# ACT's copy of the next element's turned tokens, moved by one expert group

## The diff under test

ACT calls `ready_tokens` ahead of the fifth group's activations, where it did so ahead of the fourth's. The groups count from 0, so `u == 3 * nch` is the first unit of the fourth group. Each engine runs its instructions in program order; no instruction is added or taken away, and PE's, DVE's and GpSimd's programs stay as they were.

```diff
             def mixture(t, r, after):
                 groups, nch = expert_groups(t), MOE[t]["chunks"]
                 for u in range(len(groups) * nch):
-                    if after and u == 3 * nch:
+                    if after and u == 4 * nch:
                         ready_tokens(*after)
                     if after and t != "f1" and u == 5 * nch:
                         ready_router(*after)
```

## What the kernel has to compute

```python
def _L2_ffn_ref(x, W1, b1, W2, b2, gate_W, shared_W, shared_b, gamma, beta):
    flat = x.reshape(-1, d)
    probs = softmax(flat @ gate_W)
    topk_w, topk_idx = top_k(probs, 2)
    combine = ...                       # weights of two experts for each token, 0 elsewhere
    out = 0.5 * gelu(flat @ shared_W + shared_b)
    for e in range(8):
        h = gelu(flat @ W1[e] + b1[e])
        out = out + combine[:, e:e + 1] * (h @ W2[e] + b2[e])
    ...                                 # layer norm of out
x = x + _L0_xattn_ref(ctx_1024, _layernorm(x), ...)
x = x + _L0_ffn_ref(_layernorm(x), ...)   # f0: 9 experts, silu, gated
x = x + _L1_xattn_ref(_layernorm(x), ctx_1024, ...)
x = x + _L1_ffn_ref(_layernorm(x), ...)   # f1: 9 small experts
x = x + _L2_xattn_ref(ctx_1024, _layernorm(x), ...)
x = x + _L2_ffn_ref(_layernorm(x), ...)   # f2: 8 experts, hidden width 512
x = x + _L3_xattn_ref(_layernorm(x), ctx_1024, ...)
x = x + _L3_ffn_ref(_layernorm(x), ...)   # f3: 6 experts, hidden width 512
```

## Where the time went without the edit

| | |
|---|---|
| time, median of 3 | 1198.69 us |
| the profiled execution's own time | 1200.48 us |
| its span in the trace | 1198.6 us |
| granted TensorE clock, mean | 0.958 |
| PE busy | 1056.1 us (88%) |
| DVE busy | 772.6 us (64%) |
| ACT busy | 692.2 us (58%) |

### One profiled run, no edit

The page is one execution under the profiler, slowest core; times in us unless marked ns, Lnnn a source line. Parts: engine busy times, 40 slices in busy tenths (PEclk is TensorE's granted clock), DMA queues, the critical chain, the costliest instruction groups (busy, mean ns, idle before and its releaser), DMA issues. The chain is left out here.

```text
span 1198.6 us, 27359 instructions
## 1 busy us (share of the span) xinstructions
PE 1056.1 (88%) x10502; PEld 791.5 (66%) x10502; DVE 772.6 (64%) x2408; ACT 692.2 (58%) x1399; POOL 101.9 (9%) x177
## 2 busy tenths in 40 slices
PE   5989999998999999988888878789997888888998
PEld 2666577566757789965554556579986444556888
DVE  3686487478548756668999944544342899995322
ACT  1566367366547733358888934234443888885344
POOL 2000000000000010010100022111110111000000
PEclk9999999999999999998999987779998899998999
DMA  4600000000000000040000000000001200000000
GB/s 145 168 18 2 1 2 2 1 1 2 2 1 2 2 28 1 1 140 2 2 2 2 2 1 0 1 2 1 1 1 32 75 2 2 2 2 1 6 5 10
DMA packets 24576, 20.18 MB, mean 17 GB/s; under 512 B 5799, under 2 KB 20351, under 8 KB 24319
## 3 DMA queue, kind: packets, MB, share of 16 engines
q1 hardware_dynamic: 24446, 18.43, 5.2%
HBM read 17.90 MB, written 0.52 MB: 15 GB/s over the span
## 5 line engine op out<-in xcount | busy, mean ns | idle before, releaser
L1103 ACT ACTIVATE prob<-prob,negmax 128x512 f32<-128x512 f32 x256 | 171.8, 724 | 5.1 <-DVE negmax L1442 4.1
L943 PEld LDWEIGHTS ps<-big,keysT 128*128 128x128 f32 x1184 | 144.7, 192 | 6.9 <-DVE keysT L1677 3.1
L1363 DVE CUSTOM_DVE_ANT_0 prob<-ps,bias 128x768 f32<-128x768 f32 x128 | 121.2, 952 | 43.4 <-PE ps L662 43.2
L943 PE MATMUL ps<-big,keysT 128*128 128x128 f32 x1184 | 146.5, 275 | 1.5 <-DVE keysT L1677 1.4
L1442 DVE CUSTOM_DVE_ANT_0 prob<-ps,bias 128x512 f32<-128x512 f32 x192 | 124.7, 687 | 17.3 <-PE ps L747 15.4
L1235 ACT ACTIVATE keysT<-ps,bup_f 128x256 f32<-128x256 f32 x244 | 102.1, 479 | 55.6 <-PE ps L919 55.4
L1052 ACT ACTIVATE prob<-prob,negmax 128x768 f32<-128x768 f32 x128 | 120.0, 938 | 15.1 <-DVE negmax L1363 9.2
L919 PE MATMUL ps<-xnT,big 128*128 128x256 f32 x448 | 107.1, 384 | 5.9 <-ACT keysT L1235 5.9
L1687 DVE SCALAR_TENSOR_TENSOR X<-ps,comb,X 128x128 f32<-128x128 f32 x192 | 57.3, 344 | 78.5 <-PE ps L943 76.1
L662 PE MATMUL ps<-keysT,qm 64*128 64x512 f32 (+1 forms) x512 | 98.9, 503 | 8.1 <-DVE qm L1348 2.9
L699 PE MATMUL ps<-probT,vals 128*64 128x128 f32 x1536 | 98.0, 277 | 2.8 <-DVE probT L1371 2.8
(11 more groups left out here) (199 smaller groups left out, 1538.4 us busy)
## 6 DMA issues: line engine op xcount, KB each, us to landing
big<-in_L_ffn_We_dram SPq DMA_DIRECT2D x2, 1024.0 KB, 7.0
big<-in_L_ffn_W_dram SPq DMA_DIRECT2D x2, 1024.0 KB, 7.9
ctx_tok<-in_ctx_dram SPq DMA_DIRECT2D x4, 256.0 KB, 3.0
wkv<-in_L_xattn_Wkv_dram SPq DMA_DIRECT2D x1, 1024.0 KB, 5.0
big<-in_L_ffn_We_dram SPq DMA_DIRECT2D x8, 128.0 KB, 5.9
big<-in_L_ffn_rw_dram SPq DMA_DIRECT2D x1, 1024.0 KB, 6.0
big<-in_L_ffn_sw_dram SPq DMA_DIRECT2D x2, 512.0 KB, 8.4
X<-in_x_dram SPq DMA_DIRECT2D x4, 128.0 KB, 3.3
```

Source lines behind the costliest of these rows:

```text
L943: m = mm(ps[:, 4 + n % 2, P * k:P * k + P], hT[:, u % 8 // 2, u % 2, P * k:P * k + P], w, start=(c == 0), stop=(c == nch - 1))
L1103: f(p, p, ACT.Exp, bias=negmax[:, u % 32:u % 32 + 1], scale=-1.0).then_inc(s[t + "_exped"], 1)
L1363: v.tensor_tensor_reduce(out=prob[:, u % 4, 0:nk], in0=sc, in1=bias0[:], scale=-scale, scalar=NEVER, op0=ALU.add, op1=ALU.min, accum_out=n ...
```

## Measured

Faster: a run takes 1.4% less time than it did.

The kernel after takes 1181.78 us, the median of four runs (1180.08 to 1184.10), against 1198.65 us of the kernel before. The ratio is 0.9859, with a 95% interval of 0.9837 to 0.9881: 16.9 us less, where 6.7 were forecast and 1188.5 to 1195.5 us was the range.

The account below looks back on a forecast made before the run. PE was taken to set the pace in f2 and f3; 5.9 us there plus 0.8 us in f1 and nothing in f0 made 6.7 us off 1198.7, or 1192.0 us, with a range of 1188.5 to 1195.5.

Parts of the forecast that it names:

- The mechanism in f2, f3 and f1: PE idles after the turn until ACT's copy and one activation; in f1 downward products wait for an activation behind the copy.
- PE's waits in f2 and f3: Upward products' wait for a bank ACT frees, 0.84 us, at four elements of f2 and three of f3: 5.9 us.
- a way to lose 2 us: Lower granted clock in f1 or the attention behind it adds some 2 us; slower side 1201 us, chance 0.02.
- f1: 0.8 us were forecast: In f1 PE's idle time of 0.40 us at two elements, ahead of the fourth group's downward products, goes: 0.8 us.
- The step that only two of the four elements gain: In f1 PE idles 0.40 us at two elements; at the others upward products at a lower clock cover the wait.
- f0: nothing was forecast: In f0 the fifth group's upward products cover the copy, activations and DVE's products; PE shows no idle time: nothing.
- Nothing given back: In the mixtures VectorE and the routing follow PE, so they move with it and give back none of the 6.7 us.

## Review

### Why the prediction was wrong

The mechanism in f2, f3 and f1 was right, and so was the direction. Ahead of the change in each mixture ACT stood until PE had turned the next element's tokens, PE then stood until ACT had copied them and done one activation. With the copy behind the fourth group's activations PE's wait is gone, and ACT stands for 2.32 us in f2 in place of 6.05. That 6.7 us were forecast and 16.9 came lies in one size and one missing term. **Two causes of about equal size make up the 16.9 us: PE's waits in f2 and f3, 7.7 us, which the prediction had, at 5.9, and a higher granted clock, mostly in stages that the change does not touch, about 8 us in the traces, for which its sum had nothing.** Another 1 us is f1. Of the 10.2 us that the forecast missed, the clock is some 8 and the prices of the waits 2.

**The wait of PE in f2 and f3 was read too low.** The prediction took the idle time that the trace puts ahead of PE's upward products, 0.84 us each and 5.9 us in all. Measured from start to start, the turn and the next upward product lay 1.28 us apart and lie 0.28 us apart now, and the first product group behind the wait took 0.10 us longer. That is 1.10 us for each of the seven elements, 7.7 us in all; with the copy moved in f2 and f3 alone an element of f2 went from 31.33 to 30.22 us, and the kernel took 1187.67 us, 10.4 less than before. The idle column counts from the modelled end of the last product to the start of the next. It leaves out that, without a wait, the next product begins before that end, and that its weights are loaded beside the one before. The Trainium skill says of this, in "TensorE: Matmul & The Clock Gate", in the table at its head, that PE's queue "pulls LDWEIGHTS ahead of in-flight MATMULs". The trace agrees: the load starts 0.17 us after the turn starts (800.20 and 800.03), while the turn lasts 0.44 us. The row of the weight load in the kernel before, idle for 1.08 us, would have given nearly the right price.

**The term that was missing is the granted clock.** This is the step that failed most: the sum let every stage but f1, f2 and f3 take as long as before, and the prediction knew the clock only as a way to lose 2 us. In the traces the last three elements of a2, in which no instruction moved, went from 29.44 to 23.49 us at a clock of 0.89 in place of 0.56, and the last element of a3 from 58.36 to 56.00 us at 1.00 in place of 0.94. Over the runs the mean clock lay between 0.957 and 0.967 in 19 runs of the kernel before, and between 0.967 and 0.974 in four of the kernel after. With extra products that hold the clock up in a2 and nearly all of f1 of both kernels, the change is worth 11.7 us by the medians (8.5 to 13.0 between single runs), not 16.9. So the clock gave about 5 us by that pair, and 8.3 us (5.95 + 2.36) by the two traces. The pair gives less in part because f1's wait, at the full clock, is worth more there.

**f1: 0.8 us were forecast, and about 1 came.** The step that only two of the four elements gain, because the low clock (0.50 there) hides the wait at the others, held in these traces: from copy to copy the first element went from 15.91 to 15.24 us, the two behind it from 16.34 to 16.53 and from 15.58 to 15.77, and the last, up to a2's first copy, from 8.67 to 8.00. The gain at each of the two was 0.67 us and not the 0.40 of the idle column, for the same reason as in f2. With the clock held up, each of the first three stretches of f1 fell by 0.67 us, from 14.61 to 13.94; at the full clock the wait is there at all of them.

**f0: nothing was forecast, and next to nothing came.** With the copy moved in f0 alone the time was 0.9989 of the kernel before, with an interval of 0.9975 to 1.0003, and an element of f0 took 24.55 us in place of 24.62: 0.3 us over four elements.

**Nothing given back held too.** PE's wait for VectorE's last additions of f2 is 5.5 us before and after, and from copy to copy an element of f2 and f3 kept the whole 1.10 us. At the last element of f2 the stretch from the turn to a3's first products went from 22.93 to 21.81 us.

What stays open is why the clock stays up for longer. With the copy moved in f1 alone the kernel gained 3.9 us, more than the 1.1 that f1 gave; with f2 and f3 alone 10.4, more than 7.7. But with f0 alone, a2 also became 3.0 us shorter and f1 2.5 us longer, at no gain. In a2 the clock fell in the first of the three elements in the trace before and in that with f2 and f3 alone, in the second with f1 alone and also with f0 alone, and in the third with the whole change. The end of a3 was 2.4 us shorter with the whole change and with f2 and f3 alone, but also with extra products in f1 and a2 alone. Whether it is the denser work of PE or only the place in time at which these stages fall was not separated.

### What to carry to other kernels

Where one engine's copy waits for work late in another's queue, move it behind whatever that other engine needs next, and price the wait from start to start of the products around it, not by the idle column. A kernel with stretches of low granted clock has a second account: before forecasting, list these stretches, and widen the range by what they would give or take at the other level (here 10.2 or 7.2 us for an element of a2). Where PE stands in such a stretch, products that nobody needs can shorten it (here three elements of a2 from 29.4 to 24.0 us).

### What the runs showed of the hardware

The kernel before became 9.8 us faster by more work: 50 products added on PE in the gaps of f1 and a2 brought it from 1199.38 to 1189.59 us, with the granted clock of these stretches at 1.00 in the trace. Without them it was 0.79 and 0.56, and PE was busy for 23.04 of 29.44 us in a2, with no wait longer than 0.86 us there. The Trainium skill, in "TensorE: Matmul & The Clock Gate", in the part on the clock gate, says that "the default state is throttled, and activity releases the throttle"; the runs agree that activity releases it, at 1.00 with the extra products and 0.56 without; which state is the default no run here shows. The change and the extra products together bring 21.5 us (1199.38 to 1177.86), less than the sum of the 16.9 and 9.8 us of each alone.

The last element of a3 had two lengths in seven traces and nothing between: 58.36 us in the kernel before, 58.37 us with f0 changed alone and 58.38 us with f1 changed alone; 56.00 us with the whole change, with f2 and f3 changed alone, and with the extra products in either kernel. The granted clock was 0.94 in the first and 1.00 in the second.
